# Graph layer on one core: segment maxima looked up by TensorE, edge rows gathered plain and added on VectorE, masks and half of the weight matrix's factors on ScalarE

## What was changed

- The hh chunks are put between the oo tables (T4, HHT0, T5, HHB0, T6, HHT1, T7, HHB1) and multiply into banks 4 to 7, which TensorE zeroes first (`open_banks`).
- All gathers are plain; all 68 tiles are added by VectorE. The rings hold 5 tiles and 5 dst tiles. The tiles are spread from HHT0 to PR1 instead of T4 to ON0.
- ScalarE makes the masks (Abs(FAR * (node - dst)), ring of 8); VectorE keeps a running minimum of mask - logit.
- TensorE transposes that minimum in the middle of PR1, VectorE reduces it and splits it into three bf16 parts. At PR1's end TensorE looks each edge's value up: the product of a one-hot matrix (destination x edge, made by VectorE from a broadcast copy of dst that POOL loads) and the parts, 4 tiles a group. For that dst is transposed and stored to DRAM in K0 and V0.
- The exponentials come once, behind the look-up and ahead of the last `add_x`.
- Factors of A: VectorE makes the comparison with dst for four tiles in one instruction and the remainder (hot_lo) in another, ScalarE scales the comparison to hot_hi a tile at a time, VectorE makes hot_src. TensorE adds tiles 0 to 23 between ON1's products, 24 to 69 behind.
- xn is split again, and BON0 split, only behind the last factor of A; BON1's hi halves lie on ScalarE between the copies of A and those of its transpose, its lo halves on VectorE behind z's second and fifth block.
- A is not divided by its row sums; the last rows are scaled where they are added (`rden` in `finish_rows`).

```diff
-TILES = {4: (0, 1), ...
+TILES = {HHT0: (1, 1), T5: (1, 3), HHB0: (3, 1), T6: (1, 3), HHT1: (3, 1), T7: (0, 3), HHB1: (3, 1), K0: (0, 3),
+         V0: (2, 2), K1: (3, 4), V1: (2, 3), Q0: (3, 4), Q1: (2, 3), HN0: (1, 1), ON0: (0, 1), PR0: (2, 3),
+         PR1: (2, 2)}
-SLOTS = 8
+SLOTS = 5
-SECOND = 2
+SECOND = 5
-ADDED_HERE = [t for t in range(T_GATHERED) if t % 2]
+ADDED_HERE = list(range(T_GATHERED))
+MAX_AT, LOOKUP_AT = (PR1, 0, 3), (PR1, 1, 3)
+A_AT = {(ON1, 0, 1): (0, 3), (ON1, 0, 2): (3, 8), (ON1, 1, 0): (8, 13), (ON1, 1, 1): (13, 18), (ON1, 1, 2): (18, 24)}
...
 @block.scalar
+        def masks(c, h):
+            for t in range(masked[0], masked[0] + TILES.get(c, (0, 0))[h]):
+                if t >= MASKS:
+                    act.wait_ge(edge_max, t + 1 - MASKS)
+                act.activation(other[:, t % MASKS, :], one_up, ACT.Abs, scale=FAR, bias=far_dst[:, t:t + 1]).then_inc(edge_mask, 1)
...
+        hot_tiles(A_AT[ON1, 1, 2][0], UT)
+        act.wait_ge(xnr_loaded, 16 * MT)
+        for k in range(KT):
+            act.activation(xn_hi[k][:, :, :], xn_raw[:, :, k * P:(k + 1) * P], ACT.Copy).then_inc(xn_hi_done, 1)
+        hi_half(BON0, 0)
         hi_half(BON0, 1)
         act.wait_ge(A_psum, 1)
         for b in range(NB):
             act.activation(A_raw[:, b, :], bank[4 + b][:, :], ACT.Copy, accum_out=den[:, b:b + 1]).then_inc(A_copied, 1)
+        hi_half(BON1, 0)
+        hi_half(BON1, 1)
         for s in range(MT):
             act.wait_ge(AT_psum, s + 1)
 @block.vector
-            mask_others(t)
...
+            if c == PR1:
+                catch_up()
+                reduce_maxima()
+                lo_half(HN1, 1)
+                look_up()
+                exponents()
...
+        def hot_group(g):
+            first = g * GROUP
+            if g >= 2:
+                dve.wait_ge(hot_done, GROUP * (g - 1))
+                dve.wait_ge(hot_used, GROUP * (g - 1))
+            dve.tensor_tensor(hot_dst[:, g % 2, :].rearrange("p (t n) -> p t n", n=P), along(one_up, GROUP, P),
+                              spread(dst_f[:, first:first + GROUP], GROUP, P), ALU.is_equal).then_inc(hot_dst_done, 1)
+            dve.wait_ge(hot_dst_done, g + 1)
+            dve.tensor_tensor(hot_lo[:, first % HOT:first % HOT + GROUP, :], hot_dst[:, g % 2, :].rearrange("p (t n) -> p t n", n=P),
+                              spread(ex_lo[:, first:first + GROUP], GROUP, P), ALU.mult).then_inc(hot_lo_done, 1)
+            for t in range(first, first + GROUP):
+                hot_source(t)
...
 @block.tensor
+        def look_up():
+            words = load_blocks()
+            pe.wait_ge(parts_ready, 1)
+            groups = T_GATHERED // GROUP
+            for g in range(groups):
+                pe.wait_ge(hot_T_done, g + 1)
+                for t in range(g * GROUP, (g + 1) * GROUP):
+                    at = hot_T[:, g % 2, t % GROUP * P:(t % GROUP + 1) * P]
+                    last = pe.matmul(bank[5][:, 3 * t:3 * t + 3], at, parts[:, bass.ds(block_of(words, t), 1), :].rearrange("p b i -> p (b i)"),
+                                     start=True, stop=True, skip_group_check=True)
+                last.then_inc(hot_T_used, 1)
```

More of the change, by code:

```diff
@@ L45 @@
 ROUND = 12582912.0
[L46 to L54 removed]
+FAR = 2.0 ** 110
+NONE = 3.0e38
+T0, T1, T2, T3, T4, HHT0, T5, HHB0, T6, HHT1, T7, HHB1 = range(12)
+(K0, V0, K1, V1, Q0, Q1, HN0, ON0, PR0, PR1, HN1, ON1, BON0, BON1, BHN0, BHN1) = range(12, 28)
+CHUNKS = 28
+TABLES = [T0, T1, T2, T3, T4, T5, T6, T7]
+WEIGHTS = [2, 3, 0, 1, 6, 8, 7, 9, 4, 10, 5, 11, 12, 14, 16, 17, 18, 19, 13, 20, 22, 23, 15, 21, 24, 25, 26, 27]
+BIAS_ROW = {T2: 0, T3: 1, T6: 2, T7: 3, HHT0: 4, HHT1: 5, K0: 6, HN0: 7, V0: 8, HN1: 9, K1: 10, V1: 11, ON0: 12, ON1: 13, PR0: 14, PR1: 15}
 BIASED = sorted(BIAS_ROW)
[L56 removed]
+STORED = TABLES + [HN0, ON0, PR0, PR1, HN1, ON1]
 HH = (HHT0, HHB0, HHT1, HHB1)
@@ L1206, in add_x @@
             dve.tensor_tensor(stage[:, s % 2, :], bank[b][:, :], x_part[:, i, :], ALU.add).then_inc(x_added, 1)
-        for c in range(TABLES, ON1 + 1):
-            lo_half(c, 1)
+        for c in range(T4, ON1 + 1):
+            if c != HN1:
+                lo_half(c, 1)
             if c == ON0:
@@ L1229, in _ @@
                     add_kq("q", 0, j)
+            if c == HN0:
+                invert_den(0)
+                for j in range(4):
+                    add_kq("q", 1, j)
+            if c == PR0:
+                for j in range(4):
+                    attend(1, j)
+            if c in (PR1, HN1):
+                for i in range(MT):
+                    add_x(PR0 if c == PR1 else PR1, i)
+            if c != ON1:
+                lo_half(c + 1, 0)
+            if c == T4:
+                split_feat(1)
+            if c == T7:
+                hh_logits(0, 0)
+                hh_logits(0, 1)
+            if c == K0:
+                hh_logits(1, 0)
+                hh_logits(1, 1)
+                finish_hh()
+                dve.memset(kvb[:, :, :], 0.0).then_inc(kv_cleared, 1)
+                dve.memset(vbuf[:, :, :, P:P + 1], 1.0).then_inc(kv_cleared, 1)
+            if c == ON0:
+                invert_den(1)
+            edge_work(c, 1)
             if c == K1:
@@ L1308, in _ @@
+            if c == HN1:
+                hot_group(0)
+        for g in range(1, T_GATHERED // GROUP):
+            hot_group(g)
+        hot_hh()
+        for k in range(KT):
+            dve.wait_ge(xn_hi_done, k + 1)
+            dve.tensor_tensor(xn_lo[k][:, :, :], xn_raw[:, :, k * P:(k + 1) * P], f32(xn_hi[k][:, :, :]), ALU.subtract).then_inc(xn_lo_done, 1)
+        lo_half(BON0, 0)
+        lo_half(BON0, 1)
         for s in range(MT):
@@ new lines, in transpose_dst, with transpose_maxima @@
+        def transpose_dst():
+            pe.wait_ge(hh_read, 4)
+            pe.transpose(bank[6][0:UT, 0:P], dst_f[:, :], ident[:, :]).then_inc(dst_psum, 1)
+        def transpose_maxima():
+            pe.wait_ge(edge_max, T_GATHERED)
+            pe.wait_ge(hh_max, 2)
+            pe.wait_ge(tmp_used, use_of("z", 1, 3) + 1)
+            pe.wait_ge(zb_copied, KT)
+            for b in range(NB):
+                ins = pe.transpose(bank[4][:, b * P:(b + 1) * P], run[:, b * P:(b + 1) * P], ident[:, :])
+            ins.then_inc(run_psum, 1)
```

493 lines of the change are left out of this document (263 added, 230 removed).

## The program it belongs to

```python
feat = concatenate([n_f[edge_src], n_f[edge_dst]], axis=1)       # n_f = xn
e_hh = relu(feat[:E_HH] @ W_hh + b_hh)                           # 256 edges
e_oo = relu(feat[E_HH:E_HH + E_OO] @ W_oo + b_oo)                # 1280 edges
e_ho = relu(feat[E_HH + E_OO:] @ W_ho + b_ho)                    # 6656 edges
logit = (e_f @ W_a + b_a)[:, 0]
m = segment_max(logit, edge_dst, num_segments=N)
ex = exp(logit - m[edge_dst])
alpha = ex / segment_sum(ex, edge_dst)[edge_dst]
z_f = segment_sum(alpha[:, None] * n_f[edge_src], edge_dst)
gnn = relu(concatenate([n_f, z_f], 1) @ W_hn or W_on + b)        # first 128 nodes hn, others on
x = x + gnn + linear_attention(xn) @ w_proj                      # 16 heads, q and k by elu + 1
x = x + mlp(layernorm(x))                                        # 8-bit x ternary, D -> 128 -> D
```

## The kernel as it stood

| what | value |
|---|---|
| median of 3 runs | 779.29 us |
| the profiled execution's own time | 781.34 us |
| its span in the trace | 779.6 us |
| mean granted TensorE clock | 0.909 |
| PE busy | 638.6 us |
| VectorE (DVE) busy | 535.8 us |
| ScalarE (ACT) busy | 229.2 us |
| POOL busy | 225.2 us |

### One profiled run, no edit

One profiled execution on the slowest core, in us unless ns is written; L12 is line 12 of the kernel. 1 busy time (PEld: TensorE's weight loads), 2 busy tenths in 40 slices (PEclk: granted clock), 3 DMA queues, 4 the chain that ended last, 5 costly groups with the idle time before them and its releaser, 6 DMA issues.

```text
span 779.6 us, 8283 instructions
## 1 busy us (share of the span) xinstructions
PE 638.6 (82%) x2687; PEld 469.5 (60%) x2689; DVE 535.8 (69%) x1128; ACT 229.2 (29%) x294; POOL 225.2 (29%) x175
## 2 busy tenths in 40 slices
PE   4999999999789588995996995995655676898952
PEld 3888888888668476883884653784540111686621
DVE  7878633666778794675766789334679886327996
ACT  3343243233332154434223551431230100311001
POOL 3000324665546553653764510000000000002340
PEclk9999999999979889997997998999687699799985
DMA  9654749999999997999998953561721230140202
GB/s 344 239 189 161 244 137 335 367 362 361 365 364 367 346 309 215 314 280 292 275 343 281 277 174 90 202 228 69 282 96 55 63 153 1 60 135 5 108 28 81
DMA packets 43963, 167.54 MB, mean 215 GB/s; under 512 B 5392, under 2 KB 5776, under 8 KB 36752
## 3 DMA queue, kind: packets, MB, share of 16 engines
q1 hardware_dynamic: 20736, 88.81, 31.0%
q0 software_dynamic: 20160, 73.41, 30.3%
q10 hardware_dynamic: 3024, 4.79, 2.4%
HBM read 150.21 MB, written 16.78 MB: 214 GB/s over the span
## 4 chain that ended last, share of the span: by engine, by line
PE 31%; DVE 26%; DMA 18%; issue 13%; ACT 5%; POOL 5%; DVEq 1%; ACTq 0%; POOLq 0%
DMA gathered_rows<-edge_tables,dst_row 15%; PE bank_low L1462 7%; PE bank_low L1463 7%; PE bank_low L1464 7%; DVE gathered_rows L1075 3%; POOL gathered_rows L583 3%; DMA w_raw<-in_wt 3%; DVE w_lo L893 2%; DVE hot_src L1276 2%; ACT w_hi L658 2%; PE bank_high L1657 2%; DVE gathered_rows L1069 2%; POOL gathered_dst L583 1%; DVE running_max L1099 1%; PE bank_high L1658 1%
## 5 line engine op out<-in xcount | busy, mean ns | idle before, releaser
L1462 PE MATMUL bank_low<-w_hi,xT_hi 128*128 128x512 f32 x484 | 196.4, 406 | 42.6 <-ACT bank_low L686 27.5
L1463 PE MATMUL bank_low<-w_lo,xT_hi 128*128 128x512 f32 x484 | 193.8, 400 | 0.0
L1464 PE MATMUL bank_low<-w_hi,xT_lo 128*128 128x512 f32 x484 | 193.2, 399 | 0.0
L658 ACT ACTIVATE w_hi<-w_raw 128x2048 fp32r<-128x2048 f32 x49 | 93.7, 1915 | 166.5 <-DMA w_raw<-in_wt 85.4
L1075 DVE SCALAR_TENSOR_TENSOR gathered_rows<-gathered_rows,wa_bc 128x1024 f32<-128x1024 f32 x68 | 83.4, 1227 | 75.4 <-DMA gathered_rows<-edge_tables,dst_row 73.0
L1462 PEld LDWEIGHTS bank_low<-w_hi,xT_hi 128*128 128x128 f32 x484 | 94.3, 195 | 66.4 <-ACT bank_low L686 23.9
L893 DVE TENSOR_TENSOR w_lo<-w_raw,w_hi 128x2048 fp32r<-128x2048 f32 x48 | 109.5, 2287 | 30.8 <-ACT w_hi L658 30.6
L1464 PEld LDWEIGHTS bank_low<-w_hi,xT_lo 128*128 128x128 f32 x484 | 94.2, 195 | 20.5
L1463 PEld LDWEIGHTS bank_low<-w_lo,xT_hi 128*128 128x128 f32 x484 | 94.5, 195 | 19.4
L583 POOL DMA_INDIRECT gathered_rows<-edge_tables,src_row x68 | 94.2, 1385 | 40.4 <-DMA edge_tables<-stage 20.0
L618 POOL TENSOR_TENSOR small<-small,nhalf 128x1 f32<-128x1 f32 x12 | 10.7, 891 | 258.5 <-DVE small L1356 245.6
(11 more groups left out here) (271 smaller groups left out, 945.8 us busy)
## 6 DMA issues: line engine op xcount, KB each, us to landing
w_raw<-in_wt SPq DMA_DIRECT2D x54, 1024.0 KB
edge_tables<-stage SPq DMA_DIRECT2D x32, 256.0 KB
bias_bc<-in_bias_rows ACTq DMA_DIRECT2D x16, 256.0 KB
x_in<-in_x SPq DMA_DIRECT2D x4, 512.0 KB, 9.1
xn_scratch<-xn SPq DMA_DIRECT2D x4, 512.0 KB, 5.9
node_top<-stage SPq DMA_DIRECT2D x8, 256.0 KB
x_part<-in_x SPq DMA_DIRECT2D x8, 256.0 KB, 6.0
mix_out<-stage SPq DMA_DIRECT2D x8, 256.0 KB
```

The costliest lines, as they stand in the source:

```text
L658: act.activation(w_half(c, h)[0], raw[:, h, :], ACT.Copy).then_inc(w_hi_done, 1)
L1462: pe.matmul(dest, lh, rh, start=start and i == 0, stop=False, skip_group_check=True)
L1463: pe.matmul(dest, lh, rl, start=False, stop=False, skip_group_check=True)
L1464: last = pe.matmul(dest, ll, rh, start=False, stop=last_one, skip_group_check=True)
```

## Measured

The edit saved 3.9% of the run time.

| kernel | median, us | runs | ratio to before, 95% interval |
|---|---|---|---|
| before | 780.79 | 4 | |
| after | 748.74 (744.43 to 752.91) | 4 | 0.9607 [0.9544, 0.967] |

The change makes the kernel 32 us faster, 4%. The forecast was 727, so 52 us faster; 748.74 lies inside the stated range (700 to 758) but outside the forecast's own range (712 to 742), and beside rival 2 (747). The profiled execution of the kernel after took 745.76 us, with a span of 744.0 and a mean granted clock of 0.924.

The account below looks back on a forecast made before the run. It took TensorE, idle mostly through accumulating gathers, then VectorE in the matrix, as bounds. 109.5 + 376.5 + 27 + 14.5 + 36.3 + 28.2 + 22 + 113 = 727 us; range 700 to 758.

Parts of the forecast that it names:

- rival 2: Gather part stays bound by bytes (cap 362 GB/s) or by waits (half of today's stalls stay): 747 us; chance 0.22.
- Gather part, the stalls: T4 to PR1: stalls with their half clock fall from 65.8 to 16 us (bounds 5 and 66), PR1 ending at 486.
- My own sign of error: The prediction called itself wrong if PR1 ended later than 510 us, or VectorE or ScalarE paced the look-up.
- Gather part, the bytes: Gather part: bytes stay the same, but plain gathers give back 36 to 60 us of the DMA engines' time.
- the pair: T5 + HHB0, the tightest place: 13.9 MB at 417 to 430 GB/s takes 32 to 33 us, tying with TensorE.
- VectorE: Gather part: 41.5 us of additions gained, 17.5 us of masks lost, so 306.6 us busy, below TensorE's 359.4.
- Rival 3: VectorE on the path through the whole gather part, 24 us added, PR1 ending at 559: 800 us; chance 0.05.
- Look-up: At PR1's end on TensorE: 68 tiles at 0.34 us, 23 us, plus word load 2 and 2 more, ending at 513.
- HN1: From the look-up's end to ON1's start: 14.5 us, through a hi half queued on ScalarE ahead of ON1's seeds.
- Matrix: ON1 with 24 tiles takes 36.3 us, then 44 tiles at 0.64 us paced by VectorE take 28 us, to 592.
- Behind the matrix: Last gathered tile to z's first product: a new ScalarE chain through BON1's hi halves, 22 us, to 614.
- From z on: From z's first product to the end: 110.1 us as before, plus 2 for low clock and 1 for broadcasts, 113.

Follow-up runs that it names:

- before_plain: The kernel before with all gathers plain, all 68 tiles added by VectorE and rings of 5 and 5: 757.27 us, ratio 0.9723.
- seeds_first: The kernel after with the seeds of the next chunk's banks ahead of its second hi half on ScalarE's queue: 733.62 us, ratio 0.942.
- turns: seeds_first with three orders swapped on VectorE, putting what ScalarE or TensorE waits for ahead of tile work: 727.41 us, ratio 0.9318.
- x_part_first: On a further reordered kernel with look-ups between HN1's and ON1's products (707.58 us), SP loads x's parts ahead of a weight half: 703.72 us.
- chain_later: The kernel after with BON1's two hi halves behind the four copies of A's transpose on ScalarE: 744.26 us, ratio 0.9515.
- loads_first: The kernel after with SP loading a second weight half before the table's four stores in T4 to T7: 755.99 us, ratio 0.9699.

## Looking back

### Why the prediction was right, and where it was not

The direction and the stated range held. The forecast itself was 22 us too low, outside its own 712 to 742 (chance 0.56) and where rival 2 (0.22) put it: the range held because rival 2 was in it. All of the miss is one term; the others come within 6 us each, with both signs.

1. **Gather part, the stalls: the step that failed.** "I take the stalls, with their half clock, at 16 us, a quarter of today's 65.8 ..." Measured by the same sum: 400.5 - 359.4 - 1 = 40 us. Counted directly it is 39.4: 27.6 us without work, and half of the 23.6 us of work in 30.6 us of half clock. PR1 ended at 510.2 instead of 486 (up to 515.8 in other profiles). My own sign of error, PR1 later than 510, came true. I had read the wait for accumulating gathers as the cause of *most* of TensorE's idle time. It went entirely, and the stalls fell by 26 of 65.8 us with it. The trace of before could have warned me, since it has TensorE's own waits from 109.7 to 510 us. Before, and then before_plain:

```profile
PE bank_low L1462 <- ACT bank_low L686: 26.8, 5, 9.7
...
PE bank_low L1462 <- ACT bank_low L686: 15.4, 5, 9.7
```

The longest, in K0's first half, is 9.73 us before and 9.71 in before_plain. Its seeds wait for VectorE to read the hh products (16.0 and 14.4 us), and plain gathers do not touch that. In the kernel after, much of what was left was the order of queues: seeds behind a late hi half on ScalarE, additions behind tiles on VectorE, x_part behind weights on SP. Reordering them moved PR1's end from 510.2 to 503.6 (seeds_first), 497.2 (turns) and 493.0 (x_part_first), 17 of the 24 us by which I missed it. (The medians fell by 15.1, 6.2 and 3.9 us; nearly half of the first comes at ON1.) Rival 2 had the size. It reached 747 by a cap on bytes, and said that half of today's stalls would give the same; by my own sum 33 us of stalls give 744.
2. **Gather part, the bytes.** My rate for the pair, 417 to 430 GB/s, was a little high, but rival 2's cap at 362 does not hold. before_plain moved 402 GB/s for 60 us on end at share 1.01, where the kernel before had 362 at 1.04; the kernel after had 401, 417 and 412 in the three stretches of 10 us from 165 to 195. The 358 GB/s of the Trainium skill (DMA: Bandwidth & Descriptors, Specifications) would not allow that; the trace agrees with the Trainium skill's page HBM Reference, which says that a core streaming alone measures about 425. My 36 to 60 us of the engines' time that plain gathers give back were right: 46 (before_plain).
3. **VectorE.** 24.0 us more work predicted, 311.5 - 282.6 = 28.9 measured. TensorE waits for it directly only 3.3 and 3.6 us (L1170 and L1238 above), and through ScalarE some more, as turns shows. Rival 3, VectorE on the path throughout, did not come about.
4. **Look-up.** 27 us to its end predicted, 21.6 measured (510.0 to 531.6). 0.307 us a tile, not 0.34; the word load was hidden wholly under PR1's products, since the first register instruction ran at 508.8.
5. **HN1.** 14.5 us predicted to ON1's start, 16.0 measured (531.6 to 547.6), with the hi half ahead of ON1's seeds as I said: seeds_first removes that gap.
6. **Matrix.** ON1 with 24 tiles: 36.3 us predicted, about 34.8 measured (18 tiles lie ahead of ON1's last product at 578.4, and six more end near 582.4: they start at 579.75, 0.44 apart). The 44 late tiles: 28.2 predicted, 26.5 measured, 2.38/4 = 0.595 each in steady state, paced by VectorE as said.
7. **Behind the matrix.** 22 us predicted, 23.4 measured (608.9, where the last gathered tile ends, to 632.33), through the very waits that chain_later removes. BON1's last half took 6.1 us where I had 4.85.
8. **From z on.** 113 predicted, 111.7 measured.

The sum again, by end points: PR1 +24.2 (510.2 for 486); look-up -5.6 (21.4 us from there); to ON1's start +1.5; ON1 with 24 tiles -1.5; the 44 late ones -1.7; to z +1.4; from z on -1.3. Together +17.0, which is 744 for 727. The median lies 3 us above the profiled execution's own time.

Of the change's parts: plain gathers are worth 16.4 us (taken from the whole) to 22.6 us (put in alone), the rest 8.5 to 14.8, most of it in the look-up and the matrix. The new order of chunks, the masks on ScalarE and the grouped remainders are worth nothing that these runs can tell; no run moves the order of the chunks alone.

### What to carry to other kernels

When a transfer's wait is the largest row of an engine, ask what stands behind it on *each* queue before crediting the change with the whole idle time of TensorE. Here the next limit was an instruction that needed nothing, queued behind one that waited for weights. Reordering a few lines helped on three queues (ScalarE's, VectorE's and, by less, SP's), and moving the awaited load instead (loads_first) only moved the wait onto the stores. A run of tiny products with computed addresses is cheap between large products and expensive as a block of its own.
